# A graph network's edge stages: sums signalled by halves, and column numbers and ScalarE's part in PSUM

### Which function is being tuned?

```python
# layer 0: attention with 4 heads; h_fwd = h @ W_forward.T, h_rev = h @ W_reverse.T (64 columns each)
messages = h_fwd[src] * direction[:, 0:1] + h_rev[src] * direction[:, 1:2]
scores = leaky_relu(einsum('ef,hf->eh', messages, attn[0]), 0.2)
exp_scores = exp(scores - scores.max(axis=0, keepdims=True))
sum_exp = segment_sum(exp_scores, dst)
outs = [segment_sum(messages * (exp_scores / (sum_exp[dst] + 1e-10))[:, hd:hd+1], dst) for hd in range(4)]
# layer 1: top 32 of each row of h @ W_neigh, summed over the edges of a node and divided by its degree
deg = segment_sum(ones(n_edges), dst)
neigh = segment_sum(h_sparse[src], dst) / maximum(deg, 1.0)[:, None]
# layer 2: rows of proj[etype, node], summed by dst (forward) and by src (backward), each divided by its degree
# layer 3: two attention layers with 8 heads: segment_sum(exp(att)), segment_sum(att * v) over rows = src
x = layernorm(x + layer(x))                     # after each of the four
```

### Which lines change?

In e0, e2b (and the repeated e0) the four products of a group are signalled and freed in halves of two, through six PSUM banks in turn; in e1 and e2f they are signalled and freed by whole groups, through two sets of four half-banks per pair of tiles; in e3a and e3b signalled by halves and freed by groups. Before, every tile had its own signal and its own wait. Where VectorE waited on its own earlier add, it now drains its pipeline. In e1, e2f and e2b the one-hot is made two groups ahead. In e0 the column numbers that the one-hot compares with move from SBUF to PSUM, and ScalarE's scaled reverse part moves from a ring of four in SBUF to one buffer in PSUM. A column of ones joins the sums of e0, which gives the degree, and e1's sums lose theirs. The count ahead of e0 is unrolled with two masks in turn, signals ahead of e0 come in another order, the accumulator is cleared by VectorE instead of GpSimd, and the codes for the backward sums are loaded earlier.

```diff
-        here = {"e1": here_sum, "e2f": iota[:, :], "e2b": here_sum, ...}
+        here_back = ps[:, 6, 0:P]
+        here = {"e1": here_sum, "e2f": iota[:, :], "e2b": here_back, ...}
-        lin0 = big2[:, R * G * ROW0:2 * R * G * ROW0].rearrange("p (r g w) -> p r g w", r=R, g=G)
+        lin0 = ps[:, 7, 0:G * ROW0].rearrange("p (g w) -> p g w", g=G)
...
+        SUMS, ADDS = dict.fromkeys(turn, 1) | dict.fromkeys(["e0", AGAIN, "e2b", "e3a", "e3b"], 2), \
+            dict.fromkeys(turn, 1) | dict.fromkeys(["e0", AGAIN, "e2b"], 2)
...
-                if not whole or k == 0:
-                    after(dve, of(s, "tile_sum"), tiles0[s] + n * G + (G if whole else k + 1))
-                after(dve, of(s, "tile_added"), tiles0[s] + n * G + k)
-                nc.vector.tensor_tensor(acc[:, bass.ds(b * width, width)], acc[:, bass.ds(b * width, width)],
-                                        ps[:, bank + k, 0:width], ALU.add).then_inc(sem(of(s, "tile_added")), 1)
+        THREE_HALVES = ("e0", AGAIN, "e2b")
+        def sum_of(s, n, k, width):
+            if s in THREE_HALVES:
+                return ps[:, (2 * n + k // 2) % 3 * 2 + k % 2, 0:width]
+            first_bank = 4 if s in ATTENTIONS else 0
+            at = k % 2 * 256
+            return ps[:, first_bank + n % 2 * 2 + k // 2, at:at + width]
+                if k % sums == 0:
+                    after(dve, of(s, "group_sum"), sums0[s] + SUMS[s] * n + k // sums + 1)
+                if before is None:
+                    dve.drain()
+                else:
+                    before(k)
+                added = nc.vector.tensor_tensor(acc[:, bass.ds(b * width, width)], acc[:, bass.ds(b * width, width)],
+                                                sum_of(s, n, k, width), ALU.add)
+                if k % adds == adds - 1:
+                    added.then_inc(sem(of(s, "group_added")), 1)
...
-            after(pe, of(s, "tile_added"), tiles0[s] + n * G + k - banks + 1)
-            nc.tensor.matmul(ps[:, bank + k, 0:width], onehot[:, h, k, :], rhs,
-                             start=True, stop=True).then_inc(sem(of(s, "tile_sum")), 1)
+            for k in range(G):
+                if k % adds == 0:
+                    if s in THREE_HALVES:
+                        after(pe, of(s, "group_added"), adds0[s] + max(2 * n + k // 2 - 2, 0))
+                    else:
+                        after(pe, of(s, "group_added"), adds0[s] + max(n - 1, 0))
+                last = nc.tensor.matmul(sum_of(s, n, k, width), onehot[:, h, k, :], rhs(k), start=True, stop=True)
+                if k % sums == sums - 1:
+                    last.then_inc(sem(of(s, "group_sum")), 1)
...
+        AHEAD = 2
+            for n in range(AHEAD):
+                next_one_hot(dve, s, slots, words, n)
             def body(n, h):
...
+                next_one_hot(dve, s, slots, words, n + AHEAD)
+                add_group(dve, s, block, n, width)
...
+        W0D = W0 + 1
-                after(act, of(s, "e0_ms"), n - R + 1)
+                after(act, of(s, "e0_ms"), n)
-                    last = nc.scalar.activation(lin0[:, h, k, :], rows4[:, h, k, ROW0:2 * ROW0], ACT.Copy,
+                    last = nc.scalar.activation(lin0[:, k, :], rows4[:, h, k, ROW0:2 * ROW0], ACT.Copy,
...
-                heres = bc(iota[:, :].unsqueeze(1), [P, G, P])
+                heres = bc(here_back.unsqueeze(1), [P, G, P])
...
-            with dve.Fori(0, BINS) as b:
+            for b in range(BINS):
                 count_bin(dve, b)
```

More of the change, by code:

```diff
@@ L254, in rows_summed @@
         def rows_summed(pool, s):
-            return lambda n, h: after(pool, "tile_sum", tiles0[s] + G * (n - R + 1) if n >= R else 0)
+            return lambda n, h: after(pool, "group_sum", summed(s, n - R) if n >= R else 0)
         def rows_scored(pool, s):
@@ L282, in adder @@
+        def adder(dve, s, block, n, width, before=None):
             of_tile = tile_blocks(block, n, mybir.EngineType.DVE)
+            sums, adds = G // SUMS[s], G // ADDS[s]
             def add(k):
                 b = of_tile[k]
-                if not whole or k == 0:
-                    after(dve, of(s, "tile_sum"), tiles0[s] + n * G + (G if whole else k + 1))
-                after(dve, of(s, "tile_added"), tiles0[s] + n * G + k)
-                nc.vector.tensor_tensor(acc[:, bass.ds(b * width, width)], acc[:, bass.ds(b * width, width)],
-                                        ps[:, bank + k, 0:width], ALU.add).then_inc(sem(of(s, "tile_added")), 1)
@@ L295, in add_tiles, with add_group, sum_group @@
+                if k % adds == adds - 1:
+                    added.then_inc(sem(of(s, "group_added")), 1)
+                return added
+            return add
+        def add_group(dve, s, block, n, width):
+            add = adder(dve, s, block, n, width)
             for k in range(G):
                 add(k)
-        def sum_tile(pe, s, n, h, k, bank, banks, width, rhs):
-            after(pe, of(s, "tile_added"), tiles0[s] + n * G + k - banks + 1)
-            nc.tensor.matmul(ps[:, bank + k, 0:width], onehot[:, h, k, :], rhs,
-                             start=True, stop=True).then_inc(sem(of(s, "tile_sum")), 1)
+        def sum_group(pe, s, n, h, width, rhs):
+            sums, adds = G // SUMS[s], G // ADDS[s]
+            for k in range(G):
[7 more added lines that the diff above has]
+                    last.then_inc(sem(of(s, "group_sum")), 1)
@@ L305, in sum_pe @@
         def sum_pe(pe, s, width, loop=groups):
             def body(n, h):
-                after(pe, "tile_onehot", groups0[s] + n + 1)
+                after(pe, "tile_onehot", onehots0[s] + n + 1)
                 after(pe, f"rows_ready{h}", gathered(s, n, h))
-                for k in range(G):
-                    sum_tile(pe, s, n, h, k, 0, G, width, rows[:, h * G + k, 0:width])
+                sum_group(pe, s, n, h, width, lambda k: rows[:, h * G + k, 0:width])
             loop(pe, body)
+        AHEAD = 2
@@ L313, in sum_dve, with next_one_hot @@
+        def next_one_hot(dve, s, slots, words, n):
+            if n < NG:
+                after(dve, "group_sum", summed(s, n - R) if n >= R else 0)
+                one_hot(dve, s, slots, words, n, n % R)
         def sum_dve(dve, s, slots, words, block, width, loop=groups):
+            for n in range(AHEAD):
+                next_one_hot(dve, s, slots, words, n)
             def body(n, h):
[L315 to L318, removed]
@@ L427, in count_bin @@
         def count_bin(dve, b):
[L429 to L432, removed]
+            kbf, *_ = scratch_gd
+            mask = scratch_gd[1 + b % 2]
+            after(dve, "gd_count", b - 1)
+            nc.vector.tensor_scalar(mask, kbf, iota[:, b:b + 1], 0.0, ALU.is_equal, ALU.add,
+                                    accum_out=cnt[:, b:b + 1]).then_inc(sem("gd_count"), 1)
         def rank_bin(dve, b, steps):
@@ L495, in sort_pe @@
             for half in range(2):
-                ge = tile_ge[0:NB - 1, half * (T // 2):(half + 1) * (T // 2)]
-                nc.tensor.matmul(ps[:, 4 + half, 0:T // 2], ones[0:NB - 1, :], ge, start=True, stop=True)
-                last = nc.tensor.matmul(ps[0:1, 6 + half, 0:T // 2], tend[0:NB - 1, 2:3], ge, start=True, stop=True)
+                last = nc.tensor.matmul(ps[0:1, 6 + half, 0:T // 2], tend[0:NB - 1, 2:3],
+                                        tile_ge[0:NB - 1, half * (T // 2):(half + 1) * (T // 2)], start=True, stop=True)
+            last.then_inc(sem("sort_blocks"), 1)
+            for half in range(2):
+                last = nc.tensor.matmul(ps[:, 4 + half, 0:T // 2], ones[0:NB - 1, :],
+                                        tile_ge[0:NB - 1, half * (T // 2):(half + 1) * (T // 2)], start=True, stop=True)
             last.then_inc(sem("sort_blocks"), 1)
@@ L513, in pack_codes, with top_of, less_top @@
             link(nc.vector.tensor_tensor(left[:, 0:EC].bitcast(i32), part_i, et_i, ALU.bitwise_or))
[L514 to L526, removed]
+        def top_of(dve, r):
+            dve.drain()
+            nc.vector.max(top8[:, r, :], left)
+        def less_top(dve, r):
+            dve.drain()
+            nc.vector.match_replace(left, top8[:, r, :], left, LOWEST)
         def pure_chunks(dve, link):
@@ L700, in body @@
             def body(n, h):
-                after(pe, of(s, "tile_onehot"), n + 1)
                 after(pe, of(s, "e0_weighted"), n + 1)
                 after(pe, of(s, "e0_weighted_act"), n + 1)
-                for k in range(G):
-                    sum_tile(pe, s, n, h, k, G * (h % 2), 2 * G, W0, msgA[:, h, k, 0:W0])
+                sum_group(pe, s, n, h, W0D, lambda k: msgA[:, h, k, 0:W0D])
             return body
@@ L720, in step @@
                 older = not isinstance(n, int) or n > 1
-                add = adder(dve, s, block_d, n - 2, G * (h % 2), W0, whole=True) if older else lambda k: None
+                add = adder(dve, s, block_d, n - 2, W0D) if older else lambda k: None
```

(50 more changed lines are left out.)

144 lines of the change are left out of this document (67 added, 77 removed).

### What did one profiled run look like?

How to read it: one execution, slowest core, us unless ns; L and a number is a source line. 1 busy time by engine, 2 the same in 40 slices (tenths; PEclk the granted TensorE clock), 3 DMA queues, 4 the chain that set the end, 5 groups by cost and what they waited for, 6 DMA issues and landing times.

```text
span 8809.0 us, 80105 instructions
## 1 busy us (share of the span) xinstructions
PE 5036.7 (57%) x17709; PEld 3372.6 (38%) x17709; DVE 4523.2 (51%) x11317; ACT 1228.9 (14%) x4097; POOL 5220.6 (59%) x5325
## 2 busy tenths in 40 slices
PE   3444444555643178777776555556555555555555
PEld 2333332222222033444444333335555544544554
DVE  5666658666652024444444333345555555555555
ACT  3555552000000000000000000002111112111112
POOL 4666662666667721666666666655666664666664
PEclk7777777777666589788888766667766777677776
DMA  3222222333322035444443333332222222222222
GB/s 86 48 48 49 48 49 49 91 92 90 91 79 45 19 109 162 130 134 134 135 134 104 91 92 90 92 82 82 83 82 83 81 81 75 81 82 84 82 81 69
DMA packets 499431, 753.21 MB, mean 86 GB/s; under 512 B 217890, under 2 KB 351256, under 8 KB 498712
## 3 DMA queue, kind: packets, MB, share of 16 engines
q0 software_dynamic: 236352, 604.00, 24.8%
q1 hardware_dynamic: 262616, 144.15, 5.7%
HBM read 622.95 MB, written 124.79 MB: 85 GB/s over the span
## 4 chain that ended last, share of the span: by engine, by line
PE 33%; another core or an unknown queue 26%; issue 18%; DVE 15%; POOL 3%; DVEq 2%; ACT 2%; DMA 2%; SPq 0%; ACTq 0%; POOLq 0%
PE ps L301 20%; DVE acc L289 6%; PE ps L2069 4%; PE ps L996 3%; POOL rows L249 3%; PE ps L1389 2%; PE ps L1380 2%; DVE onehot L270 1%; DVEq L275 1%; DMA rows<-table2b,slots_s 1%; DVEq L289 1%; ACT msg L687 1%; DVE top L520 1%; DVE big L732 1%
## 5 line engine op out<-in xcount | busy, mean ns | idle before, releaser
L289 DVE TENSOR_TENSOR acc<-acc,ps 128x257 f32 (+3 forms) x4992 | 1882.8, 377 | 2689.9 <-remote 1361.7
L301 PE MATMUL ps<-rows,onehot 128*128 128x257 f32 (+1 forms) x4992 | 1851.8, 505 | 1409.0 <-issue 657.8
L249 POOL DMA_INDIRECT rows<-table,slots_d x1664 | 1637.9, 984 | 976.8 <-issue 625.1
L301 PEld LDWEIGHTS ps<-rows,onehot 128*128 128x128 f32 x4992 | 1061.3, 238 | 2252.7 <-issue 1259.4
L301 PE MATMUL ps<-msg,onehot 128*128 128x136 f32 (+1 forms) x4992 | 1245.7, 411 | 721.7 <-remote 421.7
L301 PEld LDWEIGHTS ps<-msg,onehot 128*128 128x128 f32 x4992 | 993.2, 257 | 952.5 <-issue 807.6
L249 POOL DMA_INDIRECT rows<-table2f,slots_d x832 | 801.2, 963 | 751.7 <-DMA table2f<-big 323.0
L249 POOL DMA_INDIRECT rows<-table3b,slots_s x832 | 827.1, 994 | 529.0 <-DVE msg L1442 258.6
L249 POOL DMA_INDIRECT rows<-table3a,slots_s x832 | 822.9, 989 | 533.2 <-DVE msg L1442 267.1
L249 POOL DMA_INDIRECT rows<-table2b,slots_s x832 | 796.0, 957 | 427.4 <-issue 215.6
L1389 PE MATMUL ps<-big,msg 128*128 x3328 | 628.6, 348 | 665.7 <-issue 392.2
(11 more groups left out here) (308 smaller groups left out, 4493.5 us busy)
## 6 DMA issues: line engine op xcount, KB each, us to landing
table2f<-big SPq DMA_DIRECT2D x80, 640.0 KB
table2b<-msg SPq DMA_DIRECT2D x200, 256.0 KB
rows<-table,slots_d POOLq DMA_INDIRECT x1664
slots_d<-recs_d SPq DMA_DIRECT2D x832, 2.5 KB
rows<-table2f,slots_d POOLq DMA_INDIRECT x832
rows<-table2b,slots_s POOLq DMA_INDIRECT x832
rows<-table3a,slots_s POOLq DMA_INDIRECT x832
rows<-table3b,slots_s POOLq DMA_INDIRECT x832
```

The costliest lines, as they stand in the source:

```text
L249: nc.gpsimd.indirect_dma_start(out=rows[:, j, 0:width], out_offset=None, in_=table[:, :], in_offset=bass.IndirectOffsetOnAxis(ap=slots[:, ...
L289: nc.vector.tensor_tensor(acc[:, bass.ds(b * width, width)], acc[:, bass.ds(b * width, width)], ps[:, bank + k, 0:width], ALU.add).then_in ...
L301: nc.tensor.matmul(ps[:, bank + k, 0:width], onehot[:, h, k, :], rhs, start=True, stop=True).then_inc(sem(of(s, "tile_sum")), 1)
```

### How fast was the old version?

| | |
|---|---|
| time, median of 3 runs | 8786.21 us (8784.17 to 8805.4) |
| the profiled execution | 8810.75 us, span 8809.0 us |
| mean granted TensorE clock | 0.729 of full speed |
| busy share: TensorE, its weight loads | 57%, 38% |
| busy share: VectorE, ScalarE, GpSimd | 51%, 14%, 59% |
| chain that ended last | PE 33%, another core or an unknown queue 26%, issue 18%, DVE 15%, POOL 3% |
| adds to the accumulators (L289) | 4992, 1882.8 us busy |
| gathers (L249), all stages | 4992 |

### What happened to the run time?

The edit cost 1.6% of the run time.

| | before | after |
|---|---|---|
| time, median | 8799.48 us (8 runs) | 8933.64 us (8922.55 to 8946.3, 7 runs) |
| ratio to before | 1 | 1.0155, 95% interval 1.0141 to 1.0168 |
| span of the profiled execution | 8809.0 us | 8934.8 us |

What follows compares the result with a forecast made beforehand. The prediction took GpSimd's gathers to bound the kernel in the first stage, where the change acts most. It summed 44 + 85 + 11 + 30 = 170 us, so 8786 - 170 = 8616, say 8620 us, range 8450 to 8790.

Steps and rivals of the forecast that it cites:

- change by few waits: nothing: Stages other than the first two, the last two among them: few waits change, so no gain or loss was counted.
- The step that half of GpSimd's idle time comes back, 85 us: First stage: fewer signals per group and six banks let engines run on after stalls, regaining half of 170 us, 85 us.
- The base of the sum: First stage: 832 gathers took 1339 us against about 1040 us unhindered, an excess of some 300 us.
- The 44 us for moving operands to PSUM: First stage: one-hot's source and ScalarE's part leave SBUF, so gathers shorten by 0.053 us each over 832, 44 us.
- The 11 us of the count: Count ahead of the first stage: unrolling it saves its 11 us of idle time.
- The 30 us of the second stage: Second stage: one-hots made two groups ahead take a quarter of GpSimd's 128.8 us wait for TensorE's sums, 30 us.
- The strongest way to slower: First stage: one reverse-part buffer, coarser sum signals and drains spread standstills; 104 us over 208 groups, 8890 us; chance of slower 0.12.

Runs made afterwards that it cites:

- e2b: Not a run: a stage of the kernel, the backward sums of the third layer, where VectorE does little but add.
- e1: Not a run: the second stage of the kernel; its gathers span 1227.9 us before the change and 1221.4 us after.
- e2f: Not a run: a stage of the kernel, the forward sums of the third layer; its gathers took 22.5 us less after the change.
- e3a: Not a run: the first of the kernel's last two stages, the attention stages; its gathers span 1338.5 us before the change and 1397.4 us after.

### Why was the prediction wrong?

It forecast a gain of 170 us, 8620 us; the kernel took 8933.64 us, a loss of 134 us.

- **The main cause was in stages that the prediction gave nothing.** It said of the other stages, the last two among them, that they "change by few waits: nothing". The last two lost 100.5 us of the traces' 126: their gathers span 1397.4 and 1379.7 us instead of 1338.5 and 1338.1. The cause is that VectorE's first add of a group waits for two tiles' sums instead of one. With four banks and a signal for each tile put back there, the changed kernel took 8824.77 us; with the same banks and signals by halves it took 8933.71 us, so the signal alone is worth 108.9 us. With banks and signals put back there, 0.25% is left of the loss of 1.55%. The same delay put alone into the kernel before made it slower by 0.83% (0.57 to 1.09%). The diff showed a coarser signal and fewer waits; what had to be asked is what stands behind a wait in the engine's order. There it is VectorE's reduction and, behind it, the one-hot that TensorE needs next. VectorE's idle time before the first add grew from 401 to 719 us over the two stages, while that before the second fell from 125 to 1 us. Such idle time is not a loss by itself: in the forward sums of the third layer (e2f), where one signal tells of a whole group and the one-hot is made two groups ahead, it grew from 99 to 512 us, and the stage's gathers took 22.5 us less.

- **Why a wait of one tile more costs so much.** In all stages there are stretches in which sums arrive 2 to 5 us apart instead of 0.63 us. In the backward sums of the third layer (e2b) of the kernel before the adds stood at 5201.35, 5204.86 and 5208.36 us, then at 5209.07 and 5210.01. Outside such a stretch a first add in the last stages most often waited 0.22 us or not at all with a signal for each tile, and 0.67 us with halves. Inside one, the lines of one trace show waits of 0.89 and 1.20 us with VectorE's reduction between them, and those of the other a single wait of 5.06 us ahead of the reduction. With a signal for each tile the last stages go mostly four groups from one slow step to the next in 25.7 us, with halves three groups in 20.3 us: 6.43 against 6.77 us a group, and 0.34 us x 416 groups would be 141 us if every cycle were of its kind. The mean granted clock does not differ (0.720 with a signal for each tile, 0.723 with halves), so a lower mean clock is not what the halves cost. The Trainium skill, on the page TensorE: Matmul & The Clock Gate, section HAM oscillation — how this bites in real kernels, tells of a kernel whose clock falls back in every wait between its bursts. The traces agree that the clock alternates in such a rhythm, 1.00 before and 0.50 (1.2 GHz) in the stretch of e2b, but they also show tiles every 3.5 us and every 0.63 us at the same 0.50, so the granted clock alone doesn't explain the late sums. Whether the clock's alternation brings the late stretches about, or follows them, no run shows.

- **The step that half of GpSimd's idle time comes back, 85 us, had the wrong sign.** It took fewer signals and six banks for freedom. But the kernel before had eight banks there, and VectorE waited only once for all four sums of a group; the statement that every tile had its own wait does not hold for the first stage. So for VectorE its wait became finer and not coarser, and for TensorE the banks became fewer. In this stage GpSimd's idle time went from 390.1 to 462.9 us, its longest wait from 4.6 to 7.2 us. Counted over the stage's gathers, the pauses (over 2 us from start to start) grew from 161 us in 46 to 241 us in 58, above the 1.25 us that a gather takes.

- **The base of the sum was too large.** The 1339 us that the prediction took for 832 gathers was a window that went on after the last one at 1346.5 us and began after the first at 89.7 us; it held 823. The 832 took 1256.8 us, so 217 us stood above the 1040 us of unhindered gathers, not 300.

- **The 44 us for moving operands to PSUM: too large, and not shown to come from the move.** A gather's mean busy time in the first stage fell from 1.010 to 0.979 us, 26 us over 832. The Trainium skill says in the GPSIMD Engine Reference, section Specifications, that GpSimd's SBUF interfaces are shared with VectorE, with contention when an instruction of VectorE has two SBUF inputs. The trace agrees in direction: the one-hot and the add of the reverse part lost one such input each, and the gathers beside them got shorter. But the runs do not put the fall down to that: with the reverse part back in SBUF and semaphores for the drains the gathers took 0.963 us, less than in the changed kernel, and in the first of the last two stages (e3a), where no operand moved, they fell from 0.989 to 0.962 us. Nor did the 26 us become time: the stage got longer.

- **The 11 us of the count: right.** Its idle time went from 11.1 to 0.0 us. The first gather starts at 74.8 instead of 89.7 us, 14.9 us sooner, but not by the count alone: GpSimd's clearing of the accumulator, which took 5.60 us and ended just before that gather, is gone from there too.

- **The 30 us of the second stage: hardly.** Its gathers span 1221.4 instead of 1227.9 us. Of GpSimd's waits those put down to TensorE fell by 62 us, and those with no named releaser or put down to issue rose by 43 us.

- **The strongest way to slower was named and underrated.** That sums are told only by halves or groups, so that a standstill of one engine reaches the others sooner, 104 us, 8890 us, has the right kind of cause, but it was placed in the first stage and given a chance of 0.12. There VectorE had waited for all four sums at once already, so halves were no coarser for it; the loss of 54.6 us there has no known cause. The halves cost where each tile had had its own wait: in the last two stages. That the time came near the 8890 us is in part luck.

- **The drains.** They do slow VectorE: an add behind one mostly stands idle for 0.17 us (710 of 832 under 0.2 us), and a fast step of the first stage takes 5.06 instead of 3.65 us. But put alone into the kernel before, they cost 0.11% (-0.08 to 0.30%) with the same pace of 5.12 us. The Trainium skill (VectorE: DVE Perf Modes, section The DRAIN you can't avoid) says that a semaphore costs nothing beyond the flush that follows each operation anyway. The trace agrees for the semaphores: in the first stage before, 714 of 832 adds that waited on the engine's own last add stood idle under 0.1 us. An explicit drain instruction in its place is another thing and does show, as every one of the 832 adds after has a gap of more than 0.1 us.

**What stays open.** Of the first stage's 54.6 us, no part is settled, and single traces of one and the same first stage differ by 27 us (1294.1 to 1321.1 us). In the changed kernel the ring of four buffers for ScalarE's part, put back into SBUF, gave 8903.39 us (ratio 1.0105 against 1.0155, intervals apart) and semaphores instead of drains 8913.96 us (1.0128, intervals overlapping). Both together gave 1.0143 on another chip. In the kernel before, one buffer, in SBUF (1.0006), the drains (1.0011) and the stricter wait for six banks (0.9997) each cost nothing. What is left is a joint effect, the halves' signals there, or the moves of the column numbers and of ScalarE's part to PSUM; none of these was tried alone. The granted clock of the stage fell from 0.71 to 0.63, but it is 0.63 too with the ring put back, where the stage is shorter, and 0.69 without the drains, where it is longer, so it does not go with the span. What makes TensorE's sums late in stretches isn't known either.

### What carries over to other kernels?

Before merging per-tile signals into one per pair or group, look at what stands behind the waiting instruction in its engine's order: work that needs no sum at all, and on which the producer itself depends, turns a saved signal into a stall. Where the one-hot that TensorE needs next was already made, two groups ahead, signals by whole groups went with shorter stages (e1 by 6.5 us, e2f by 22.5 us); the two were not tried apart. A pace faster than the bound may be given away (VectorE's step grew from 3.65 to 5.1 us in the kernel before at no measurable cost), while a later start of an add in each group of the last two stages cost 109 us. And price a stage from its first to its last instruction, not in a window chosen by eye.

### What did the hardware show beyond what was expected?

- TensorE's sums come in two regimes: in e2b of the kernel before, mostly 0.63 us a tile, or 2.1 to 5.6 us a tile for some 17 us, again and again; at a granted clock of 0.50 (1.2 GHz) both were seen.
- The last stages mostly hold three groups in 20.3 us or four in 25.7 us per such cycle. With the change the cycles of three groups went from 24 of 104 to 113 of 128: a small delay shifted the share of the two rather than stretching every group.
- The kernel before took 8801.45, 8863.09, 8805.31 and 8795.09 us on four chips. One of them is slower by 0.7%, more than several of the effects looked for, so times from two chips are compared only by their ratios to the kernel before on the same chip.
